# A two-layer graph network on one core: end written out by stages, first two tiles' one-hots in two parts, bias split as columns

**Trace summary.** The page is one execution under the profiler, slowest core; times in us unless marked ns, Lnnn a source line. Parts: engine busy times, 40 slices in busy tenths (PEclk is TensorE's granted clock), DMA queues, the critical chain, the costliest instruction groups (busy, mean ns, idle before and its releaser), DMA issues.

```text
span 450.9 us, 14655 instructions
## 1 busy us (share of the span) xinstructions
PE 401.9 (89%) x5423; PEld 360.2 (80%) x5423; DVE 379.0 (84%) x714; ACT 310.2 (69%) x929; POOL 46.9 (10%) x75
## 2 busy tenths in 40 slices
PE   0579899897899959999999999999999999999933
PEld 0348676685677749999999999999999999999822
DVE  2788999899999999998988989898888898896143
ACT  1476969998899914656767777777667666767721
POOL 5454000000000049700000000000000000000000
PEclk9988989999999979999999999999999999999955
DMA  5373389888878000000000000000000000000000
GB/s 128 97 258 119 116 244 304 298 227 268 312 228 268 35 0 1 3 3 1 7 6 9 6 8 13 6 7 9 7 7 7 7 7 7 7 7 9 10 7 18
DMA packets 31289, 34.74 MB, mean 77 GB/s; under 512 B 4566, under 2 KB 31232, under 8 KB 31232
## 3 DMA queue, kind: packets, MB, share of 16 engines
q1 hardware_dynamic: 28000, 33.63, 24.0%
q10 hardware_dynamic: 2400, 0.06, 0.3%
q0 software_dynamic: 832, 0.24, 0.3%
HBM read 32.33 MB, written 1.60 MB: 75 GB/s over the span
## 4 chain that ended last, share of the span: by engine, by line
PE 73%; DVE 15%; DMA 4%; issue 4%; SPq 2%; ACT 1%; DVEq 0%
PE bank L1132 33%; PE bank L1122 16%; PE bank L1067 7%; PE bank L1053 3%; DVE arena L801 3%; PE bank L1176 3%; DMA arena<-in_edge_attr 3%; DVE arena L792 3%; PE bank L1141 2%; PE bank L1173 1%; PE bank L1153 1%; PE bank L1174 1%; DVE rank_all L787 1%; PE bank L1171 1%; DMA dst_all<-in_dst 1%
## 5 line engine op out<-in xcount | busy, mean ns | idle before, releaser
L1132 PE MATMUL bank<-arena,x_sb 125*128 125x125 f32 x1250 | 160.4, 279 | 0.0
L1132 PEld LDWEIGHTS bank<-arena,x_sb 125*128 125x128 f32 x1250 | 147.2, 192 | 2.7
L587 ACT ACTIVATE arena<-bank 125x500 f32<-125x500 f32 (+1 forms) x175 | 94.4, 546 | 69.3 <-PE bank L1122 37.3
L843 DVE TENSOR_TENSOR arena<-arena,records 128x3328 f16<-128x3328 f16 x50 | 95.3, 1908 | 0.3 <-issue 0.3
L1122 PE MATMUL bank<-arena 128*128 128x125 f16 x1300 | 85.2, 220 | 4.0 <-DVE arena L843 4.0
L1122 PEld LDWEIGHTS bank<-arena 128*128 128x128 f16 x1300 | 79.7, 99 | 4.7 <-issue 4.1
L522 ACT ACTIVATE arena<-number,lo_now 128x96 f32<-128x96 f32 (+2 forms) x300 | 76.4, 340 | 0.9
L1067 PE MATMUL bank<-arena 128*32 128x128 f32 x1800 | 59.4, 287 | 1.7 <-issue 1.3
L1067 PEld LDWEIGHTS bank<-arena 128*32 128x32 f32 x1800 | 51.1, 116 | 5.6 <-issue 3.2
L838 DVE TENSOR_TENSOR arena<-records,node_no 128x3328 f16<-128x3328 f16 x25 | 48.4, 1935 | 3.9 <-issue 3.3
L834 DVE TENSOR_TENSOR arena<-records,node_no 128x3328 f16<-128x3328 f16 x25 | 47.8, 1913 | 0.4 <-ACT records L550 0.4
(11 more groups left out here) (145 smaller groups left out, 471.8 us busy)
## 6 DMA issues: line engine op xcount, KB each, us to landing
arena<-in_edge_attr SPq DMA_DIRECT2D x25, 1152.0 KB, 8.1
x_sb<-in_x SPq DMA_DIRECT2D x5, 312.5 KB
out<-result SPq DMA_DIRECT2D x25, 62.5 KB
src_rows<-in_src SPq DMA_DIRECT2D x24, 9.0 KB
w_rows<-in_edge_weight POOLq DMA_DIRECT2D x20, 9.0 KB, 3.3
dst_rows<-in_dst SPq DMA_DIRECT2D x18, 9.0 KB
dst_all<-in_dst SPq DMA_DIRECT2D x1, 207.5 KB
w_sb<-in_L_gnn_W SPq DMA_DIRECT2D x2, 64.0 KB
```

Of the source, the lines that this page charges most:

```text
L587: nc.scalar.activation(adj[k][:, 0:n], adj_ps[k][0:W, 0:n], ACT.Copy).then_inc(s["adj"], 1)
L843: TT(by_pairs(weighted[p][k]), by_pairs(src1h), from_records(b, 2 + k), ALU.mult).then_inc(s["weighted"], 1)
L1132: i = MM(agg0_ps[p][:, 0:W], x_sb[:, slot, :], adj[ORDER[p][q]][:, c * W:(c + 1) * W], start=(slot == 0), stop=(slot == TILES - 1))
```

**Timings so far.**

| what | value |
|---|---|
| median of 3 runs | 452.72 us (451.92 to 453.25) |
| the profiled execution | 452.65 us, span 450.9 us |
| busy: TensorE, VectorE, ScalarE, GpSimd | 401.9, 379.0, 310.2, 46.9 us |
| first one-hot instruction of tile 0 on VectorE starts | 160.06 us |
| 160 to 165 us: TensorE busy, granted clock | 3.40 of 5 us, 0.93 |
| 165 to 170 us | 2.07 of 5 us, 0.50 |
| 170 to 180 us | 10.00 of 10 us, 0.94 |
| last aggregation of the last tile ends | 426.44 us |
| 426 to 437 us | 5.84 of 11 us, 0.71 |
| 437 to 451 us | 3.85 of 14 us, 0.50 |

**Task.**

```python
# x (3125,128), src, dst (53125,) sorted by dst, edge_attr (53125,128), edge_weight (53125,)
def gnn0(x, edge_row, edge_col, edge_vals, weight):
    msgs = x[edge_col] * edge_vals[:, None]
    return jax.ops.segment_sum(msgs, edge_row, num_segments=n) @ weight

def gnn1(x, edge_attr, u, W1, b1, g1, be1, W2, b2, g2, be2, W3, b3, edge_index, batch):
    agg = jax.ops.segment_sum(edge_attr, edge_index[1], num_segments=x.shape[0])
    h = jnp.concatenate([x, agg, jnp.broadcast_to(u, (x.shape[0], 16))], axis=1)
    h = _layer_norm(jax.nn.relu(h @ W1 + b1), g1, be1)
    h = _layer_norm(jax.nn.relu(h @ W2 + b2), g2, be2)
    return h @ W3 + b3

x = _layernorm(x + gnn0(x, src, dst, edge_weight, weight))
x = _layernorm(x + gnn1(x, edge_attr, u, ...))
```

**Modification.** The rounds after the last tile are no longer those of the loop. Each engine has them written out: every stage has instructions and semaphores of its own, and PSUM banks of its own; in each round the stage that the last tile is in goes first on TensorE and VectorE, and the others follow. For the last tile itself the norms of its turn are on VectorE, and its last aggregation stands at the end of its own turn.

The one-hots of tiles 0 and 1 are made in two parts of 13 slots each, and a tile's own second list of records moves from slot 25 to slot 0. Tile 0's blocks and aggregations alternate by threes. The sum of the flag stands ahead of the last turning of sums.

The bias row is made as a column: one matmul and one copy in window 16, the split of a 128x3 array on GpSimd, and three matmuls with the identity that turn the parts into rows. b2 and b3 are loaded as columns. The memset of the ones beside u moves to the start of GpSimd's program.

```diff
...
+HALVES = ((0, SLOTS // 2), (SLOTS // 2, SLOTS))
...
+        bias = [sb(f"bias{i}", [D, 3]) for i in range(SPLIT)]
+        bias_part, ident_bf = sb("bias_part", [D, SPLIT, 3], BF16), sb("ident_bf", [P, P], BF16)
...
+        bias_ps, row_ps = banks[7][0:D, 0:1], banks[6][0:SPLIT, 0:3 * D]
+        drain_turn_ps = [None] + [banks[k][:, 0:W] for k in (7, 6, 4)]
+        drain_ps = [banks[k][0:W, 0:D] for k in (5, 0, 1, 2)]
...
+        def made(b, n=1):
+
+            return n * (b + 1 + min(b + 1, len(HALVES))) if isinstance(b, int) else (b + 1 + len(HALVES)) * n
...
+            nc.gpsimd.memset(u_one[:], 1.0).then_inc(s["u_one"], 1)
...
             nc.gpsimd.memset(ones_bf[:], 1.0).then_inc(s["ones_bf"], 1)
-            nc.gpsimd.memset(u_rep[:], 1.0).then_inc(s["u_rep"], 1)
-            pool.wait_ge(s["u_rep"], 1)
+            pool.wait_ge(s["ident"], 4)
+            nc.gpsimd.tensor_copy(ident_bf[:], ident[:]).then_inc(s["ones_bf"], 1)
             pool.wait_ge(s["weights_in"], 16 * n_weights)
-            nc.gpsimd.tensor_copy(u_rep[0:D_U, :], u_col[:].to_broadcast([D_U, SPLIT])).then_inc(s["u_rep"], 1)
-
-
-            pool.wait_ge(s["row"], 1)
-            rest, n = row, 0
+            pool.wait_ge(s["bias"], 1)
+            n = 0
             for k in range(SPLIT):
-                nc.gpsimd.tensor_copy(row_part[k][:], rest[:]).then_inc(s["row_steps"], 1)
+                nc.gpsimd.tensor_copy(bias_part[:, k, :], bias[k][:]).then_inc(s["bias_part"], 1)
                 n += 1
-                pool.wait_ge(s["row_steps"], n)
                 if k < SPLIT - 1:
-                    nc.gpsimd.tensor_tensor(row_rest[k][:], rest[:], row_part[k][:], ALU.subtract) \
-                      .then_inc(s["row_steps"], 1)
+                    pool.wait_ge(s["bias_part"], n)
+                    nc.gpsimd.tensor_tensor(bias[k + 1][:], bias[k][:], bias_part[:, k, :], ALU.subtract) \
+                      .then_inc(s["bias_part"], 1)
                     n += 1
-                    rest = row_rest[k]
-                nc.gpsimd.tensor_scalar(row_own[k][:], row_part[k][:], ident[0:SPLIT, k:k + 1], None, ALU.mult) \
-                  .then_inc(s["row_steps"], 1)
-                n += 1
-                pool.wait_ge(s["row_steps"], n)
-            nc.gpsimd.tensor_tensor(row_sum[:], row_own[0][:], row_own[1][:], ALU.add).then_inc(s["row_steps"], 1)
-            pool.wait_ge(s["row_steps"], n + 1)
-            nc.gpsimd.tensor_tensor(row_parts[:], row_sum[:], row_own[2][:], ALU.add).then_inc(s["row_steps"], 1)
-            assert n + 2 == N_ROW_STEPS
+                    pool.wait_ge(s["bias_part"], n)
...
+                          (u_one[0:D_U, :], u.rearrange("a n -> n a")),
+                          (bias[0][:, 1:2], b2.rearrange("(n a) -> n a", a=1)), (bias[0][:, 2:3], b3.rearrange("(n a) -> n a", a=1)),
...
+                if isinstance(g, int) and g == PART_ENDS[-2]:
+                    act.wait_ge(s["bias_mm"], 1)
+                    nc.scalar.activation(bias[0][:, 0:1], bias_ps, ACT.Copy).then_inc(s["bias"], 1)
...
+            nc.scalar.activation(row_parts[:], row_ps, ACT.Copy).then_inc(s["row"], 1)
...
-            tile_steps(act, tile)
+            tile_steps(act, tile, TILES)
+
+            def take_own(r):
+                if r == 0:
+                    act.wait_ge(s["layer_mm"], TILES - 1)
+                else:
+                    act.wait_ge(d_mm[1], r)
+                nc.scalar.activation(agg1_own[:], cols(agg1, TILES - 2 + r), ACT.Copy).then_inc(s["agg1_own"], 1)
+
+            def take_turned(k, r):
+                act.wait_ge(d_turn_mm[k], r + 1)
+                if r == 0:
+                    act.wait_ge(s["layer_mm"], TILES - 1)
+                else:
+                    act.wait_ge(d_mm[k], r)
+                if k == 1:
+                    i = nc.scalar.activation(turned[:, 0, :], drain_turn_ps[1], ACT.Copy)
+                else:
+                    gamma, beta = ((g1_sb, be1_sb), (g2_sb, be2_sb))[k - 2]
+                    i = nc.scalar.activation(turned[:, k - 1, :], drain_turn_ps[k], ACT.Identity, scale=gamma[:, 0:1],
+                                             bias=beta[:, 0:1])
+                i.then_inc(d_turned[k], 1)
+
+            def keep_normed(r):
+                if r == 0:
+                    act.wait_ge(s["normed"], TILES - 1)
+                else:
+                    act.wait_ge(d_normed[0], r)
+                nc.scalar.activation(x1_kept[:, TILES - 2 + r, :], normed[:, 0, :], ACT.Copy).then_inc(s["kept"], 1)
+
+            def relu(k, r):
+                act.wait_ge(d_mm[k], r + 1)
+                if r == 0:
+                    act.wait_ge(s["normed"], TILES - 1)
+                else:
+                    act.wait_ge(d_normed[k], r)
+                nc.scalar.activation(to_norm[:, k, :], drain_ps[k], ACT.Relu).then_inc(d_sums[k], 1)
+
+            def root(k, r):
+                act.wait_ge(d_mean_var[k], r + 1)
+                if r == 0:
+                    act.wait_ge(s["rstd"], TILES - 1)
+                else:
+                    act.wait_ge(d_rstd[k], r)
+                nc.scalar.activation(std[:, k:k + 1], mean_var[:, k, 1:2], ACT.Sqrt, bias=eps[:, 0:1]).then_inc(d_std[k], 1)
+
+            take_own(0)
+            take_turned(1, 0)
+            act.wait_ge(s["agg_mm"], BATCHES * TILES)
+            nc.scalar.activation(agg0_t[:], agg0_ps[(TILES - 1) % 2][:, 0:W], ACT.Copy, scale=1.0 / W_SCALE) \
+                .then_inc(s["agg0"], 1)
+            take_turned(2, 0)
+            take_turned(3, 0)
+            keep_normed(0)
+            relu(1, 0)
+            relu(2, 0)
+            root(0, 0)
+            take_own(1)
+
+            take_turned(1, 1)
+            for k in (1, 2, 3):
+                root(k, 0)
+            relu(1, 1)
+            take_turned(2, 1)
+            take_turned(3, 1)
+            root(1, 1)
+            keep_normed(1)
+            relu(2, 1)
+
+            take_turned(2, 2)
+            for k in (2, 3):
+                root(k, 1)
+            relu(2, 2)
+            take_turned(3, 2)
+            root(2, 2)
+
+            take_turned(3, 3)
+            root(3, 2)
+            root(3, 3)
...
-            target_one_hot(0, 0)
-            source_one_hot(0)
-            weigh(0, 0, 0)
+            target_one_hot(0, 0, HALVES[0])
+            source_one_hot(0, HALVES[0])
+            weigh(0, 0, 0, HALVES[0])
...
-            weigh(0, 0, 1)
+            weigh(0, 0, 1, HALVES[0])
+            target_one_hot(0, 0, HALVES[1])
+            source_one_hot(0, HALVES[1])
+            for k in range(PARTS):
+                weigh(0, 0, k, HALVES[1])
...
-                more = new and not (isinstance(b, int) and b == TILES - 1)
-                if more:
+                last = isinstance(b, int) and b == TILES - 1
+                more = new and not last
+                halved = isinstance(b, int) and b == 0
+                if halved:
+                    for at in HALVES:
+                        source_one_hot(1, at)
+                        target_one_hot(1, 1, at)
+                        for k in range(PARTS):
+                            weigh(1, 1, k, at)
+                elif more:
...
+                    if last:
 
                         dve.wait_ge(s["turn_mm"], b - 1)
-                        if lo <= 1:
-                            dve.wait_ge(s["kept"], b - 1)
-                        for k in range(lo, STAGES - 1):
+                        dve.wait_ge(s["kept"], b - 1)
+                        for k in range(STAGES - 1):
                             i = TS(normed[:, k, :], to_norm[:, k, :], mean_var[:, k, 0:1], rstd[:, k:k + 1],
                                    ALU.subtract, ALU.mult)
                         i.then_inc(s["normed"], 1)
-                    if hi == STAGES and not new:
-                        wait_count(dve, s_out[p], 8 * (b - STAGES - p))
-                        TS(result[p][:], to_norm[:, 3, :], mean_var[:, 3, 0:1], rstd[:, 3:4], ALU.subtract, ALU.mult) \
-                            .then_inc(s["result"], 1)
-
-            tile_steps(dve, tile)
+                        scale_result(b - STAGES)
...
+            tile_steps(dve, tile, TILES)
+
+            def add(k, r):
+                dve.wait_ge(d_mm[k], r + 1)
+                if r == 0:
+                    dve.wait_ge(s["normed"], TILES - 1)
+                    dve.wait_ge(s["result"], TILES - STAGES)
+                else:
+                    dve.wait_ge(s["result"], TILES - STAGES + r)
+                if k == 0:
+                    kept = x_sb[:, TILES - 1, :]
+                else:
+                    dve.wait_ge(s["kept"], TILES - STAGES + 1 + r)
+                    kept = x1_kept[:, TILES - STAGES + r, :]
+                TT(to_norm[:, k, :], drain_ps[k], kept, ALU.add).then_inc(d_sums[k], 1)
+
+            def moments(ks, r):
+                for k in ks:
+                    if r == 0:
```

(210 more changed lines are left out.)

22 lines of the change are left out of this document (8 added, 14 removed).

**Estimate beforehand.** TensorE's own work was taken as the bound, except at the first tiles and the end, where it is not kept busy. 452.7 - 2.3 - 5.4 + 0.3 = 445.3 us, between 442.8 and 448.5.

**Effect.** Run time went down by 1.2%.

| | us | ratio to the kernel before |
|---|---|---|
| before | 452.99, median of 4 runs | |
| with the change | 447.91, median of 4 runs (447.64 to 448.75) | 0.9882 (0.9837 to 0.9928) |

The kernel became 1.2% faster, about 5 us. The profiled execution took 447.64 us with a span of 445.7 us. Forecast were 445.3 us in a range of 442.8 to 448.5.

The account below looks back on a forecast made before the run.

Parts of the forecast that it names:

- The end: Four rounds after the last tile: put at 3.6, 4.9, 4.4 and 3.8 us, 16.7 instead of 22.1, 5.4 less.
- The first tiles: Start of tiles: VectorE saves about 2 us less some 0.4, plus 1.1 slack; tile 2 starts about 2.3 us earlier.
- The loop over windows: Window loop before the tiles: one small matmul and one copy added, costing at most 0.3 us.
- The clock as the cause: Window loop, rival in a follow-up: TensorE's half clock in window 15 causes the loss; kernel stays at 447.5 to 448.2 us.
- The way to a slower kernel: Tiles 0 and 1: TensorE at half clock adds up to 8 us, end saves only 3; about 458 us, slower 0.02.

**Why the time came inside the range although one term failed.**

The change made the kernel 5 us faster (447.9 us, ratio 0.988); 7.4 were forecast. The main cause of the gain is the end of the kernel, written out by stages: from the last aggregation to the last result it took 15.4 us instead of 22.1. The main cause of the shortfall is a wait in the loop over windows, which cost 3.7 us: ScalarE's copy of the bias column waited 4.3 us for a matmul. With that one matmul issued one window earlier, and nothing else changed, the kernel took 442.8 us, ratio 0.977. The forecast of 445.3 us was 2.6 us too low, with the time still inside its range of 442.8 to 448.5. That it stayed inside is in part luck, as told below.

- **The end, forecast as 5.4 us saved.** The mechanism, that the last tile needs only one stage in a round and the others can go behind it, fits the trace; the size was too small. The four rounds were put at 3.6, 4.9, 4.4 and 3.8 us and took 3.6, 4.2, 3.9 and 3.7, so 6.7 were saved. The middle ones were charged for the other stages of VectorE and ScalarE; most of these went by while TensorE turned and multiplied (in the second round VectorE's from 431.44 to 433.74 us, TensorE's turn and matmuls from 431.58 to 433.49). With the old rounds put back the kernel took 452.2 us, and its trace showed 21.8 us for them. What the order of the stages, the separate semaphores and the last aggregation's new place each give was not tried apart.

- **The first tiles, forecast as 2.3 us gained.** 2.5 were gained, from the first one-hot to tile 2's blocks (26.5 us before, 24.1 after). The forecast said that TensorE's earlier start is kept only as far as VectorE lets it, and so it came. TensorE started 4.8 us after the first one-hot instead of 7.9 (4.1 were forecast). VectorE's own row, up to the end of its last instruction for tile 2, went from 25.5 to 24.0 us, 1.5 less, where 2 less 0.4 were forecast, and the 1.1 us by which it had been ahead of TensorE shrank to 0.1. But the forecast's own terms, 2 less 0.4 plus 1.1, make 2.7 and not 2.3, so that the figure came so near is partly luck.

  What it did not say is that the parts need each other. Before the change TensorE worked without a gap from its first block at 167.93 us until tile 2 at 186.60, and VectorE was done 1.1 us earlier, so the limit was TensorE's late start. With the one-hots made whole again and the bias split still off that stretch, it took 27.1 us: taking the split away gained nothing by itself. (There TensorE's own work took 19.3 us instead of 18.7. Tile 0's new order by threes was in it, and the clock was low for longer, 0.58 and 0.74 from 170 to 175 and 175 to 180 us; which of the two it was, no run separates.) The halves gained 3.1 us. With the halves and the old split together the stretch took 29.9 us, 5.8 longer than in the changed kernel: with the earlier start VectorE is the limit, its half instructions took up to 1.7 us beside GpSimd instead of 1.0, TensorE stood idle for 3.6 us and then ran at half clock. The Trainium skill, page "SBUF — State Buffer", section "Who interferes with whom", states that a VectorE instruction with two SBUF inputs contends with a GpSimd instruction that reads SBUF. The trace agrees in the main: 1.73 us beside GpSimd instructions on the bias rows, 1.02 us for the same kind of half before GpSimd had begun. One half inside a GpSimd instruction took only 1.01 us, and that GpSimd instruction took 2.85 us where it had taken 2.01.

- **The loop over windows, forecast as 0.3 us lost.** This was the step that failed. The added matmul and copy were charged by their size (they take 0.38 and 0.17 us), and not by their place. ScalarE makes its part of the one-hots one window ahead of TensorE. The copy stands in ScalarE's order before window 17, its matmul in TensorE's order behind window 16. So ScalarE had to let TensorE catch up a whole window before it could begin the next one, TensorE then waited 3.1 us for it in turn, and VectorE 2.5 us for TensorE. The step between the two windows took 9.6 us instead of 4.9. Before the change VectorE sets the pace here, nearly without idle time; from window 17 on ScalarE does, with 4.87 us for every window, so that 3.7 us of the delay are never made up. From the last part of window 15's one-hots to the first one-hot of tile 0 it took 51.9 us before the change, 55.4 to 55.6 in three kernels that have this wait, and 51.9 in two that lack it.

- **The clock as the cause.** In the changed kernel TensorE's granted clock was 0.56 from 110 to 115 us, the lower level, 1.2 GHz, for most of that stretch. In the 5 us before, TensorE had been busy for 2.3; so it had before the change, where the clock stayed at 1.00, and why it fell here is open. The low clock does not account for the 3.7 us: with the bias split put back as a row the clock was 0.67 from 105 to 110 us and 0.99 from 110 to 115, and the stretch took 51.9 us; with the end put back it was 0.66 and 1.00, and the stretch took 55.4.

- **The way to a slower kernel**, half clock through both first tiles, did not come. From 170 to 175 us the clock was 0.76, from 175 on 1.00.

The terms partly cancel: 1.3 us more from the end, 0.2 more from the first tiles, 3.3 lost beyond what was forecast for the loop. That gives 7.4 + 1.5 - 3.3 = 5.6 against 5.2 in the spans; 0.3 of the rest are the three transposes of the last turn, which now stand ahead of the last aggregation. Without the 1.5 us that the end and the first tiles gave beyond their forecast the kernel would have taken 449.4 us, outside the range.

What stays open: moving the matmul gained 5.0 us by the two ratios and 4.3 between the spans of the two profiled executions. Of these, 3.7 lie in the stretch shown and 0.7 ahead of window 15, where the six profiles differ by up to 3.2 us through the same instructions. Why they do was not tried.

**What to carry to other kernels.**

Price a small instruction by what stands ahead of it in both engines' orders: a wait of an engine that runs ahead for one that follows can cost the lead, whatever the size of the two instructions (here a copy of 0.17 us cost 3.7). Put the producer where it is done by the time the leading engine comes to it.

Before a term is given to an engine, look for the engine that has no gap in the stretch; a small slack of another one says only that it will be next. And two changes to one stretch can be worth nothing or harm alone and gain together, so they are best priced together.

In a pipeline that runs dry, each round needs only the last item's stage to be done before the next; issue it first on every engine (here four rounds took 15.4 us instead of 22.1).

**What the runs showed that was not expected.**

GpSimd's small operations on 3x384 elements cost VectorE more when VectorE's instructions were halved. From the first one-hot to the last of tile 2 VectorE took 28.4 us beside the split (159.73 to 188.16) and 24.0 without it (159.27 to 183.24), a loss of 4.5 us; with whole one-hots the excesses in the kernel before added up to about 2.

The loop over windows up to window 15 ended anywhere from 106.5 to 109.7 us, with the same instructions in it. A difference of a microsecond or two between two profiles of this kernel should be read from stretches, not from spans.
